# Attention units: the order of the source blocks inside each half image

## The diff under test

The order of the 7 source blocks t inside a half. The upper half took 0, 1, ..., 6, the lower 6, 5, ..., 0; now blocks with many targets and blocks with few alternate. In units of target rows (windows of 28 and 14 rows together) the upper half had 25, 28, 26, 22, 15, 7, 3 and has 25, 3, 28, 7, 26, 15, 22; the lower had 24, 28, 27, 23, 17, 9, 4 and has 24, 4, 28, 9, 27, 17, 23. A block of more than 18 rows takes two chunks for each head, the others one. Nothing else is edited; the numbers of chunks and of matmuls stay the same, and the places that are derived from the order follow it.

```diff
-        units = [(p, h, t) for p in range(PAIRS) for h in range(2)
-                 for t in (range(NB) if h == 0 else range(NB - 1, -1, -1))]
+
+        ORDER = ((0, 6, 1, 5, 2, 4, 3), (6, 0, 5, 1, 4, 2, 3))
+        units = [(p, h, t) for p in range(PAIRS) for h in range(2) for t in ORDER[h]]
```

## What the kernel has to compute

```python
q = jax.nn.sigmoid(q); k = jax.nn.sigmoid(k)
v = v / jnp.maximum(jnp.linalg.norm(v, axis=1, keepdims=True), 1e-12)
Ik = _integral(k)
Ikv = _integral(jnp.einsum('bfhw,bghw->bfghw', k, v))
for w in (1, 2, 4):
    ws = Hh // w
    wk, wkv = _box(Ik, ws, Hh, Ww), _box(Ikv, ws, Hh, Ww)
    attn = jnp.einsum('bdhw,bdfhw->bfhw', q, wkv)
    norm = jnp.einsum('bdhw,bdhw->bhw', q, wk)
    outs.append((attn / (norm[:, None] + 1e-06)).reshape(b, C, Hh, Ww))
return jnp.einsum('bchw,oc->bohw', jnp.concatenate(outs, axis=1), Wout) + bout
```

## Where the time went without the edit

| | |
|---|---|
| median of 3 runs | 5185.75 us (5181.8 to 5194.06) |
| profiled execution | 5187.09 us, span 5185.2 us |
| TensorE busy | 4669.4 us, 90% |
| VectorE busy | 2645.9 us, 51% |
| ScalarE busy | 2264.0 us, 44% |
| GpSimd busy | 642.5 us, 12% |
| granted TensorE clock, mean | 0.947 of full |
| first and last score matmul | 3930.4 and 5141.3 us |

### Its profile

How to read it: one execution, slowest core, us unless ns; L and a number is a source line. 1 busy time by engine, 2 the same in 40 slices (tenths; PEclk the granted TensorE clock), 3 DMA queues, 4 the chain that set the end, 5 groups by cost and what they waited for, 6 DMA issues and landing times. The chain is left out here.

```text
span 5185.2 us, 107964 instructions
## 1 busy us (share of the span) xinstructions
PE 4669.4 (90%) x42040; PEld 3429.0 (66%) x42040; DVE 2645.9 (51%) x4107; ACT 2264.0 (44%) x4153; POOL 642.5 (12%) x756
## 2 busy tenths in 40 slices
PE   4499999999999947799999999999987988898887
PEld 2287888888888924566666666766655655565554
DVE  5634344444444156534444343443437777776774
ACT  4634333333334246423333333333326666666664
POOL 0000000000000000000000000000003454454453
PEclk9799999999999978899999999999998989998898
DMA  4212222212212053312113121131203333323331
GB/s 167 84 53 72 78 63 72 64 61 71 81 54 78 33 177 115 92 43 83 60 52 94 46 83 60 53 94 46 82 26 85 89 83 94 85 62 85 84 88 47
DMA packets 124144, 393.76 MB, mean 76 GB/s; under 512 B 34798, under 2 KB 53726, under 8 KB 119444
## 3 DMA queue, kind: packets, MB, share of 16 engines
q1 hardware_dynamic: 123636, 386.44, 24.7%
HBM read 300.32 MB, written 66.18 MB: 71 GB/s over the span
## 5 line engine op out<-in xcount | busy, mean ns | idle before, releaser
L140 PE MATMUL m_ps_y<-weights,m_hh 128*112 128x512 f16 (+1 forms) x6720 | 1366.5, 360 | 37.0 <-issue 23.0
L140 PEld LDWEIGHTS l_ps_h<-l_xo,weights 128*128 128x128 f16 x13824 | 1169.7, 98 | 47.5 <-issue 13.8
L140 PE MATMUL l_ps_h<-l_xo,weights 128*128 128x224 f16 (+1 forms) x13824 | 1192.0, 248 | 9.8 <-issue 9.1
L140 PEld LDWEIGHTS m_ps_y<-weights,m_hh 128*112 128x112 f16 x6720 | 846.0, 131 | 480.5 <-issue 54.1
L1854 DVE SCALAR_TENSOR_TENSOR a_sm<-a_ring,a_sm 112x392 f16<-112x392 f32 (+9 forms) x1408 | 626.8, 492 | 252.3 <-ACT a_sm L1998 249.7
L1998 ACT ACTIVATE a_sm<-a_ring 112x392 f16<-112x392 f32 (+9 forms) x1408 | 558.3, 451 | 322.7 <-PE a_ring L2114 212.0
L1741 POOL TENSOR_TENSOR a_sm<-a_sm,a_mask 112x392 f16<-112x392 f16 (+4 forms) x640 | 524.3, 831 | 633.0 <-DVE a_sm L1854 574.5
L1374 DVE TENSOR_TENSOR m_y<-m_ps_y,m_y 112x512 f16<-112x512 f32 x280 | 178.3, 637 | 798.8 <-ACT m_y L1330 798.6
L2135 PE MATMUL a_acc<-a_sm,a_v 112*64 112x392 f16 (+7 forms) x6720 | 540.6, 293 | 34.6 <-ACT a_raw L1981 23.5
L1330 ACT ACTIVATE m_y<-m_ps_y 112x512 f16<-112x512 f32 x280 | 154.4, 552 | 912.0 <-PE m_ps_y L140 912.0
L2102 PE MATMUL a_ring<-a_stacks 128*112 128x336 f16 (+11 forms) x1984 | 429.7, 303 | 79.4 <-DVE a_sm L1854 51.7
(11 more groups left out here) (177 smaller groups left out, 4046.3 us busy)
## 6 DMA issues: line engine op xcount, KB each, us to landing
l_cm<-pos_d SPq DMA_DIRECT2D x56, 882.0 KB, 5.9
m_cm<-pos_d SPq DMA_DIRECT2D x56, 882.0 KB, 6.5
a_stacks<-q_d SPq DMA_DIRECT2D x288, 98.0 KB, 2.3
h_d<-l_h SPq DMA_DIRECT2D x56, 448.0 KB, 3.2
o_h<-h_d SPq DMA_DIRECT2D x56, 448.0 KB, 3.8
m_h<-h_d SPq DMA_DIRECT2D x56, 448.0 KB, 3.4
l_row<-pos_d SPq DMA_DIRECT2D x56, 441.0 KB, 7.0
m_row<-pos_d SPq DMA_DIRECT2D x56, 441.0 KB, 7.1
```

The costliest lines, as they stand in the source:

```text
L140: mm = pe.matmul(out, lhs(a), rhs(b), start=start and i == 0, stop=stop and i == 2, skip_group_check=True)
```

## Measured

New time over old: 1.0043, so close to no change.

The changed kernel takes 5211.78 us (median of 5 runs, 5193.16 to 5215.25) against 5184.03 us before (5 runs, 5181.8 to 5194.06): the ratio is 1.0043, with a 95% interval of 1.0033 to 1.0054. It is slower by about 28 us, where 15 us less was forecast.

The account below looks back on a forecast made before the run. The prediction took TensorE to bound the attention, busy 175 to 180 of 200 us. It summed 5185.75 - 20 + 5 to about 5170 us, with a range of 5135 to 5210 us.

Parts of the forecast that it names:

- The change leaves all this work as it is, so it can move only the waits.: In the attention, engine work stays the same; only the 20 to 25 us per 200 us when TensorE waits can move.
- Normalising of the outputs: At two half-ends per image, GpSimd's normalising is ready earlier; half of 39 us of TensorE waits goes, 20 us less.
- Copies of the accumulators: At a half's end, all three accumulators close together, so copies delay the next half's first bank reads: 5 us more.
- The turns between long and short blocks: Before a gather, a long block still has two long scores and a short block between; nothing charged.
- The rival named in the prediction: At each long-short turn TensorE waits 0.3 us more, 58 us in all: 5224 us; chance of over 0.2% slower 0.28.

## Review

### Why the prediction was wrong

**The cause.** The change made the kernel slower because TensorE ran longer at 1.2 GHz: 255 us of the attention instead of 201, by the clock records of the two traces. TensorE was busy in 219 and 164 us of them, 55 us more. What such time costs is seen inside the changed kernel, where the same image, with the same matmuls, took 153.9 us at a mean granted clock of 0.95 and 163.4 us at 0.87 (before, each took about 157 us at 0.91): there TensorE's busy time was 12.1 us longer with 28.4 us more of it at 1.2 GHz, 0.42 us for each. So the 55 us cost about 23 us, an estimate, where the attention as a whole grew by 22 us in the traced runs. The new order itself came out even: TensorE's idle time fell by 12 us, and some 12 us of busy time were added that the clock does not explain. With 0.42 us taken off for each microsecond of work at 1.2 GHz, the second to the sixth image take 148.0 us on the mean before and 147.9 us after.

The clock as the cause was tested twice. With matmuls on constants filling the waits, which cut the time at 1.2 GHz to 117 us in the old order and 106 us in the new, the two orders took 5189.62 and 5190.96 us. With the normalising of v cut to a few elements, and a clock of 0.94 in both, they took 5153.97 and 5156.45 us. So 1.3 and 2.5 us of the 28 us between the orders are left when the clock is nearly alike, uncertain by some 7 and 12 us.

**"The change leaves all this work as it is, so it can move only the waits."** This step failed. The matmuls were indeed as many, 42040, but TensorE's busy time is not fixed by them: in the attention it rose from 1090.25 to 1124.39 us. The sum held idle time alone, and no term for the granted clock, although the two windows of the kernel before that it rested on show it at 0.88 and 0.91.

**Normalising of the outputs, 20 us less.** The prediction counted on half of some 39 us that TensorE loses where ScalarE, waiting for GpSimd, converts the normalised outputs, twice in an image. Right in direction, but about half the size. One such stretch, in the fourth image, lost 2.41 us of TensorE before and 1.50 us after; in the second and the sixth image, which ran at the highest clock, the wait of 1.2 to 1.3 us was followed by one of 1.25 us behind a copy, so nothing was gained there. Counted from the first score of a half to that of the next, as a mean of the second to seventh images, TensorE's idle time fell from 2.1 to 1.8 us in the half with the first stretch and from 3.2 to 2.2 us in the half with the second: about 10 us in eight images. The clock could take more than that back: the second of these halves took 22.7 us at 0.92 and 24.1 us at 0.86. All idle time in the attention fell by 12 us.

**Copies of the accumulators, 5 us more.** As all three accumulators close with a half's last block, the prediction expected more waiting for their copies. Wrong in sign: TensorE's waits for these copies fell from 22.0 to 7.1 us between 4000 us and the end of the attention.

**The turns between long and short blocks, nothing charged.** The prediction held that a long block still had enough work behind it before its gather. Too kind, though where the cost lies is not shown. With the price of the lower clock taken off, an image keeps TensorE busy about 1.5 us longer than before, 12 us in eight, with no wait; no run here tells which matmuls these are. And in the last half, where the next image's v is normalised, TensorE waited 4.53 and 2.37 us instead of 3.94 and 1.22 us, 1.74 us more in each of seven images, 12 us: a term that the sum did not have. By these estimates the new order would have been about as fast as the old one at a like clock, not 15 us faster.

**The rival named in the prediction,** 0.3 us at each long-short turn and 5224 us, came nearer in time than the forecast but not in mechanism: such a cost, 58 us, would have stayed when both orders ran at nearly the same clock, and there they were 1.3 and 2.5 us apart.

**How an order moves the clock.** In these traces the falls come where TensorE waits, and the orders place their waits differently. In the changed kernel the clock fell in the waits behind v ahead of the third image and was down for most of that image's first half, which took 20.0 us at 0.61; in the sixth image the same half took 15.5 us at 0.91. In the sixth half of an image the wait for the next image's input grew from 1.62 to 2.15 us, and the clock, which had stayed at 1.00 there, was 0.86 in three of the seven images that have this wait, 0.92 to 0.93 in two and 1.00 in two. But the longer wait is not needed for it: with the new order in the first and the last half of an image alone, this half kept its old order and its wait of 1.6 us, and in the third image its clock was 0.86 all the same. The Trainium skill (TensorE: Matmul & The Clock Gate, "The HAM clock gate") says that the gate's monitor is free-running and not reset by a kernel, so that the same kernel is slowed by different amounts from run to run. The runs agree: the changed kernel's five took 5193.16 us at a mean clock of 0.946 and 5208.74 to 5215.25 us at 0.941 to 0.944. The one run at 0.946 lies among the old order's eleven runs on record at that clock, 5186.42 to 5195.32 us. Inside one run, too, the second to the sixth image of the changed kernel ran at 0.87 to 0.95.

**What stays open.** Which wait pulls the clock down could not be settled. With the order changed in the six inner halves of an image alone the kernel took 5206.18 us, in its first and last half alone 5208.63 us, each some 20 us over the old order's 5188.12 us in those runs: in the first the clock records add up to 262 us at 1.2 GHz, with a new wait of 3.07 us in the second half and the third at 0.77; in the second to 218 us, with 10 us more idle time. The losses do not add. Nor is a remainder of some us excluded: with the waits filled, and with the normalising of v cut, the new order had 11 and 13 us less at 1.2 GHz (106 against 117, and 140 against 153), worth about 5 us, and was still 1.3 and 2.5 us behind.

### What to carry to other kernels

Where TensorE bounds a stage, a reordering that leaves the matmuls alone can still change their duration: put the granted clock of each stretch beside its idle time, and give the clock a term of its own in the sum. Idle time saved is not yet time saved: here 12 us of it were matched by some 12 us of longer busy time at a like clock, and the clock decided the rest. Whether removing the longest wait pays is to be measured: cutting the normalising of v, behind which the longest waits stand, brought 30 us in the old order where 84 were forecast. To tell the clock from the order, compare stretches with the same instructions at different clocks inside one trace, and run both orders with the cause of the fall taken away.

### What was not expected of the hardware

In the kernel before, the images fell into step: each of the second to the sixth took 156.6 to 157.6 us at a clock of 0.91, with the falls at the same places. After the reordering the same loop body took 153.9, 163.4, 161.8, 161.9 and 155.1 us at 0.95, 0.87, 0.88, 0.87 and 0.94. The same work so differed by up to 9.5 us an image with the clock, where the order had saved 1.5 us of idle time an image (12 us in eight).
